# Expert products of two more slots in three parts, their casts on VectorE, and the second half's slots one place later

### What is the reference?

```python
# layer 0: one of three small GELU networks per sample, residual, layer norm
# layer 1: layer norm, norm over tokens, style (gamma, beta) per sample, then
probs = softmax(h_flat @ router_w)
gates, idx = top_k(probs, 2); gates = gates / gates.sum(-1)
hid = relu(einsum('nd,edf->nef', h_flat, exp_w1) + exp_b1)   # e: 8 experts, f: 512
eout = einsum('nef,efd->ned', hid, exp_w2) + exp_b2
y = einsum('ned,ne->nd', eout, combine)                      # every expert, gated
x = x + y
# layer 2: adapter of width 32 with weights picked by domain, residual, layer norm
# layer 3: rotation of feature pairs by cos/sin of theta and phi, per sample
```

### What does the change do?

The slots are reordered so that the second half of samples begins at the seventh slot. Units 4 to 7 (experts 2 and 3 for the first half) are made in three parts; VectorE casts their high part from the float32 ReLU. The high and low weight casts are moved to fit, those of expert 0's second matrix are added, and the rotation rows, the gate copy with the sine, and a constant row are placed elsewhere.

```diff
-SLOTS = ((0, 4, 0), (0, 4, 1), (0, 4, 2), (0, 4, 3), (0, 4, 4), (4, 8, 0), (4, 8, 1), (0, 4, 5), (4, 8, 2), (0, 4, 6),
+SLOTS = ((0, 4, 0), (0, 4, 1), (0, 4, 2), (0, 4, 3), (0, 4, 4), (0, 4, 5), (4, 8, 0), (4, 8, 1), (4, 8, 2), (0, 4, 6),
          (4, 8, 3), (0, 4, 7), (4, 8, 4), (4, 8, 5), (4, 6, 6), (4, 6, 7), (6, 8, 6), (6, 8, 7))
-SECOND = (1, 5, 2, 3, 6, 7, 4)
+SECOND = (2, 3, 0, 1, 4, 5, 6, 7)
...
+CAST_UNITS = (4, 5, 6, 7)
...
 def split_unit(u):
 
-    return FIRST_SPLIT <= u < LAST_SPLIT
+    return u in CAST_UNITS or FIRST_SPLIT <= u < LAST_SPLIT
...
             store_gates(1)
             for s in range(FIRST_OF_SECOND, NS):
                 load_gates(s)
-                if s == FIRST_OF_SECOND + 3:
+                if s == FIRST_OF_SECOND + 6:
                     spread_rotation()
 
             sp.wait_ge(res_ready[0], 1)
...
             inverse_root(n1, 4, 8)
             inverse_root(n2, 4, 8)
             add_out(0)
+            add_out(1)
             inverse_root(n3, 4, 8)
-            for s in range(1, 4):
-                add_out(s)
+            add_out(2)
+            add_out(3)
             pick_adapters()
+            pool.wait_ge(adapt_picked, NB)
+            V.memset(gT[A:A + 1, :], 1.0).then_inc(gT_one, 1)
             for s in range(4, LAST_SUMMED):
                 if s != LAST_OF_FIRST:
                     add_out(s)
...
                     else:
                         act.wait_ge(hid_used, USE_END[u - NHID])
                 ins = A_(chunk(hid, n), src, ACT.Relu, bias=b)
-                if split_unit(u):
+                if split_unit(u) and u not in CAST_UNITS:
                     if split_unit(u - NBUF):
                         act.wait_ge(hid_used, USE_END[u - NBUF])
                     ins = A_(chunk(hidh, n), src, ACT.Relu, bias=b)
...
                     first_high(2)
                     styled(1)
                     first_high(3)
+                    second_high(2)
+                    second_high(3)
                     gate_exp(0)
                 if u == 2:
                     first_high(4)
...
                 if u == 7:
                     first_sum(1)
                 if u == 8:
+                    first_high(5)
+                    second_high(0)
+                if u == 9:
                     styled(2)
                     second_high(1)
-                if u == 9:
-                    first_high(5)
                 if u == 10:
+                    second_high(4)
+                if u == 11:
                     gate_exp(1)
                     second_high(5)
-                if u == 11:
-                    second_high(2)
+                if u == 13:
                     turned_gates(1)
                     act.wait_ge(ang_set, 1)
                     A_(trig[:], ang[:], ACT.Sin).then_inc(trig_done, 1)
-                if u == 13:
-                    second_high(3)
-                if u == 14:
+                if u == 16:
+                    adapter_rows(0)
                     first_high(6)
+                if u == 17:
                     second_high(6)
-                if u == 16:
+                if u == 18:
                     first_high(7)
                     second_high(7)
-                    adapter_rows(0)
-                if u == 17:
-                    second_high(4)
-                if u == 18:
                     adapter_rows(1)
                 if u == 20:
                     bring_in(ACT.Gelu)
...
                 dve.wait_ge(hid_f, USE_END[u])
                 if split_unit(u - NBUF):
                     dve.wait_ge(hid_used, USE_END[u - NBUF])
+                if u in CAST_UNITS:
+                    V.tensor_copy(hidh[u % NBUF][:], hid[u % NHID]).then_inc(cast_ready, 1)
+                    dve.wait_ge(cast_ready, CAST_UNITS.index(u) + 1)
                 V.tensor_tensor(hidl[u % NBUF][:], hid[u % NHID], hidh[u % NBUF][:].bitcast(F32),
                                 ALU.subtract).then_inc(hid_lo, 1)
 
...
             V.tensor_tensor(adapt_w[0:A, :, A], adapt_w[0:A, :, A], ws("emb", A), ALU.add).then_inc(adapt_in, 1)
             first_low(2)
             split_styled(1)
+            second_low(2)
+            second_low(3)
             best_logits(0)
             combine(0)
             q2 = first_stats(2)
...
             second_rows(2, q2)
             q2 = second_stats(2)
             first_low(4)
+            split_hidden(4)
             dve.wait_ge(inv_ready, q2)
             V.scalar_tensor_tensor(nmr[:, gs[1]], n2.mv[:, gs[1], 0], -1.0, n2.inv[:, gs[1]],
                                    ALU.mult, ALU.mult).then_inc(nmr_ready, 1)
             gate_out(0)
+            split_hidden(5)
             gate_out(1)
+            split_hidden(6)
+            split_hidden(7)
             q2 = turned_stats(2)
+            first_low(5)
             style_factors(2, q2)
             gate_out(2)
+            second_low(0)
             split_styled(2)
+            gate_out(3)
             best_logits(1)
+            second_low(1)
             combine(1)
-            second_low(1)
-            first_low(5)
-            second_low(5)
-            gate_out(3)
             domains()
             centered_up()
             reduced_angles()
-            V.memset(gT[A:A + 1, :], 1.0).then_inc(gT_one, 1)
-            second_low(2)
+            split_hidden(12)
             gate_out(4)
             for u in range(FIRST_SPLIT, LAST_SPLIT):
-                split_hidden(u)
+                if u > FIRST_SPLIT:
+                    split_hidden(u)
                 if u % 2 == 1:
                     s = (u - 3) // 2
                     gate_out(s)
                     if s == LAST_OF_FIRST:
                         add_gated(s)
-                if u == 14:
+                if u == 22:
                     rotation_rows()
-                    second_low(3)
-                if u == 15:
+                if u == 16:
                     first_low(6)
+                if u == 17:
+                    second_low(4)
+                    second_low(5)
                     second_low(6)
-                if u == 17:
+                if u == 19:
                     first_low(7)
                     second_low(7)
-                if u == 19:
-                    second_low(4)
             dve.wait_ge(rot_done, 16)
             root = last_stats(0, 4, 1)
             gate_out(NS - 5)
...
                 else:
                     if n == 0:
                         pe.wait_ge(ld_first[1], 16)
-                    if s == 2 and c == 0:
+                    if s == 4 and c == 0:
                         pe.wait_ge(ld_rest[1], 16)
                     pe.wait_ge(hid_f, n + 1)
                     M(o, w2raw[:, e, cs], chunk(hid, n), start=first, stop=last).then_inc(hid_used, 1)
...
                     to_features(2)
                     pe.wait_ge(combT_ready, 1)
                     start_sum(1)
-                if n == 28:
+                if n == 30:
                     route(1)
-                if n == 31:
+                if n == 34:
                     pe.wait_ge(x2T_init, 2)
                     turn_gates(1)
                 if n == 38:
```

More of the change, by code:

```diff
@@ L105, in split_unit @@
 def split_unit(u):
-    return FIRST_SPLIT <= u < LAST_SPLIT
+    return u in CAST_UNITS or FIRST_SPLIT <= u < LAST_SPLIT
 def splits_until(u):
-    return min(max(u - FIRST_SPLIT + 1, 0), LAST_SPLIT - FIRST_SPLIT)
+    return sum(split_unit(v) for v in range(u + 1))
 def build(nc, x_feat, cols, ints, angles, w_l0, w_small, rows, w1, w2, consts, out):
@@ L348, in build @@
         w2_lo = sem("w2_lo")
+        cast_ready = sem("cast_ready")
         hid_mm = sem("hid_mm")
```

### What did one profiled run look like?

How to read it: one execution, slowest core, us unless ns; L and a number is a source line. 1 busy time by engine, 2 the same in 40 slices (tenths; PEclk the granted TensorE clock), 3 DMA queues, 4 the chain that set the end, 5 groups by cost and what they waited for, 6 DMA issues and landing times.

```text
span 141.7 us, 2179 instructions
## 1 busy us (share of the span) xinstructions
PE 135.0 (95%) x670; PEld 104.5 (74%) x670; DVE 91.2 (64%) x295; ACT 98.7 (70%) x186; POOL 26.7 (19%) x43
## 2 busy tenths in 40 slices
PE   6999999999999999999999999999999999999950
PEld 6987878889988464666577777888888688997540
DVE  0398599876994044399877989483575534961673
ACT  3566999943839536658899999999998672565010
POOL 0032122110215005202363022020220002500210
PEclk9999999999999999999999999999999999999995
DMA  4799930000047503311847199934434205260011
GB/s 110 264 416 443 434 151 0 2 0 0 5 108 232 109 0 60 60 31 36 224 122 128 24 243 262 297 90 77 99 75 85 37 0 85 67 149 0 2 37 37
DMA packets 7419, 16.30 MB, mean 115 GB/s; under 512 B 1224, under 2 KB 2400, under 8 KB 7024
## 3 DMA queue, kind: packets, MB, share of 16 engines
q1 hardware_dynamic: 5104, 12.41, 26.6%
q0 software_dynamic: 1872, 3.41, 13.7%
q10 hardware_dynamic: 432, 0.35, 0.8%
HBM read 12.18 MB, written 0.57 MB: 90 GB/s over the span
## 4 chain that ended last, share of the span: by engine, by line
PE 76%; issue 9%; DVE 7%; POOL 4%; ACT 1%; DVEq 0%; POOLq 0%; ACTq 0%
PE bank L1283 11%; PE bank L1257 9%; PE bank L1261 8%; PE bank L1258 8%; PE bank L1274 6%; PE bank L1275 5%; PE bank L1276 5%; PE bank L1200 4%; POOL n_inv L476 3%; PE bank L1156 3%; PE bank L1148 2%; PE bank L1287 2%; PE bank L1295 2%; PE bank L1302 2%; PE bank L1177 1%
## 5 line engine op out<-in xcount | busy, mean ns | idle before, releaser
L624 ACT ACTIVATE w2m<-bank,wsm 128x512 f32<-128x512 f32 (+1 forms) x60 | 35.2, 609 | 10.4 <-PE bank L1261 9.5
L1257 PE MATMUL bank<-hsh,w1h 128*128 128x512 f32 (+1 forms) x80 | 35.1, 439 | 0.4 <-DVE hsh L865 0.4
L1261 PE MATMUL bank<-hsl,w1h 128*128 128x512 f32 (+1 forms) x80 | 28.0, 350 | 0.0
L1258 PE MATMUL bank<-hsh,w1l 128*128 128x512 f32 (+1 forms) x80 | 28.0, 350 | 0.0
L1283 PE MATMUL bank<-w2m,w2raw 128*128 128x256 f32 (+1 forms) x72 | 24.3, 451 | 0.0
L958 DVE TENSOR_TENSOR hidl<-w2m,hidh 128x1024 fp32r<-128x1024 f32 x12 | 14.7, 1223 | 14.2 <-ACT hidh L628 14.2
L628 ACT ACTIVATE hidh<-bank,wsm 128x512 fp32r<-128x512 f32 x32 | 22.1, 692 | 0.0
L1257 PEld LDWEIGHTS bank<-hsh,w1h 128*128 128x128 f32 x80 | 15.1, 188 | 6.6 <-issue 3.8
L476 POOL TENSOR_TENSOR n_inv<-n_v,expo 128x2 f32<-128x2 f32 (+1 forms) x12 | 10.1, 845 | 51.5 <-DVE n_v L804 51.5
L1258 PEld LDWEIGHTS bank<-hsh,w1l 128*128 128x128 f32 x80 | 15.1, 189 | 4.1 <-issue 2.4
L1261 PEld LDWEIGHTS bank<-hsl,w1h 128*128 128x128 f32 x80 | 15.1, 188 | 2.5 <-DVE hsl L867 0.4
(11 more groups left out here) (166 smaller groups left out, 213.5 us busy)
## 6 DMA issues: line engine op xcount, KB each, us to landing
xb<-gates_all SPq DMA_DIRECT2D x7, 256.0 KB, 3.7
cg<-gates_all SPq DMA_DIRECT2D x7, 256.0 KB, 4.0
branch<-z POOLq DMA_DIRECT2D x7, 256.0 KB, 4.2
w1raw<-w SPq DMA_DIRECT2D x1, 1536.0 KB, 10.8
w2raw<-w SPq DMA_DIRECT2D x1, 1536.0 KB, 13.8
branch<-x POOLq DMA_DIRECT2D x6, 256.0 KB, 3.7
rot<-rot_all SPq DMA_DIRECT2D x1, 1536.0 KB, 7.7
w1raw<-w SPq DMA_DIRECT2D x1, 512.0 KB, 6.4
```

The lines of the kernel that those rows point to most:

```text
L624: ins = A_(chunk(hid, n), src, ACT.Relu, bias=b)
L1257: M(o, w1h[w][:, cs], high, start=True, stop=False)
L1258: M(o, w1l[w][:, cs], high, start=False, stop=False)
L1261: M(o, w1h[w][:, cs], low, start=False, stop=True).then_inc(hid_mm, 1)
```

### How fast was the old version?

| what | before |
|---|---|
| median of three runs | 143.79 us (143.67 to 143.92) |
| profiled execution | 143.54 us, span 141.7 us |
| TensorE busy | 135.0 us, 95% |
| ScalarE busy | 98.7 us, 70% |
| VectorE busy | 91.2 us, 64% |
| GpSimd busy | 26.7 us, 19% |

### What did the forecast say?

TensorE was taken to bound the kernel: 1.3 us of cheaper products and a 0.4 us wait go, 1.7 us in all, less a new 0.5 us wait: net 1.2 us off, 142.6 us, range 141.8 to 144.0 us.

### What happened to the run time?

The kernel now needs 1.2% less time.

The changed kernel takes 142.25 us, median of six runs (141.82 to 142.78), beside 143.73 us for the kernel before (143.40 to 144.23). The ratio is 0.988 with a 95% interval of 0.9853 to 0.9907: faster by 1.2%. The profiled execution took 142.38 us, with a span of 140.6 us.

A forecast was written before the change was run, and what follows sets the result against it.

The forecast's parts named there:

- What bounds: Where the change acts, TensorE sets the time: busy for 95% of the span, its first expert product waiting 0.4 us in all.
- The products: Second-layer chunks of units 4 to 7: three parts take 0.70 us against 0.86 us raw; eight chunks save about 1.3 us.
- The wait of the second half: TensorE's 0.4 us wait for the second half's styled activations goes, as its first slot comes one place later.
- The new wait: TensorE comes for the third split unit at 49.4 us, VectorE has it ready near 49.9 us: 0.5 us added.
- The way to the other side: In the split stretch ScalarE's ReLUs fall behind, TensorE waits some 2 us: 144.6 us; slower was given 0.15.

### Why was the prediction right in direction and near in size?

- **What bounds.** The prediction took TensorE as the limit and summed its work and waits. That held: from the first expert product that is 512 columns wide (near 40 us) to the adapter, TensorE was busy for 70.97 of 71.38 us before and for 69.32 of 69.69 us after. From that product to the end of the kernel it was 101.60 us before and 99.94 us after. The main cause of the gain is two things together on TensorE: eight cheaper second-layer chunks, and a second half that comes a slot later and is no longer waited for. With the new slot order and the moved casts and rows, but raw products, this stretch took 100.76 us (kernel 142.78 us), with the split products in the old order 101.14 us (kernel 143.32 us), with both 99.94 us (kernel 142.25 us).
- **The products.** The prediction set 0.16 us for a chunk, 1.3 us in all. With the third unit's high part written by ScalarE, so that TensorE waited nowhere between the first whole-width expert product and the transposes of the second half's features, the five chunks there took 10.79 - 9.92 = 0.87 us less, 0.174 us each; eight of them make 1.39 us. A raw chunk holds TensorE for 0.86 us, the three parts for 0.69 us. The Trainium skill's page "FP8 and Floating Point Precision", section "TensorE Precision Notes", says that a true FP32 product makes four passes through the array. The trace comes near it: 0.86 us is 3.7 times the 0.23 us that one part takes, and three parts save 0.17 us.
- **The wait of the second half: the term that was mis-sized.** The prediction took its price to be the 0.4 us of idle time that the profile lists. Its real price was 0.84 us: 2.41 us between two raw outputs that are 1.57 us apart where nothing waits. Behind the listed idle time came a second, unlisted wait for the low half of the activations, whose product started at 57.64 us, 0.06 us after VectorE had ended that half; and behind the two stops the next products started 0.31 and 0.34 us later instead of 0.23 us. These 0.44 us are nearly all of the difference between the 1.2 us that was forecast and the 1.66 us that the stages gave; the other misses cancel.
- **The new wait.** The prediction counted 0.5 us for the third of VectorE's splits, from two durations and the order of the queue. The trace has 0.68 us between two products instead of 0.23 us, so 0.45 us, and 0.08 us more to the next one; with the high part of the third unit written by ScalarE instead of VectorE the stretch up to the transposes took 9.92 us instead of 10.45 us, 0.53 us less, and the kernel 141.61 us. The prediction took the five second-layer outputs ahead of the transposes for a row; in the trace a chunk of the first layer stands behind the first of them, and the fifth is the one that waits, as forecast. VectorE's cast of 1024 columns was estimated at 0.7 us and took 0.69 us.
- **The two parts meet at the second half's first slot.** The prediction added them up and did not say this. With the old slot order the cheaper products only brought TensorE sooner to the second half's first slot: that wait grew from 0.4 to 1.2 us and the stretch from the transposes to the late split outputs took 21.22 us instead of 20.97 us. With the late slot the same products shortened that stretch from 20.03 to 19.51 us. That the parts are worth more together over the whole kernel is not shown: alone they took 1.00 and 0.46 us off the medians, together 1.48 us.
- **The way to the other side.** The prediction feared that ScalarE, with the gate copy and the sine inside the split stretch, would fall behind by some 2 us. It did not: ScalarE had the gate copy and the sine from 70.4 to 72.5 us, and TensorE's products kept their spacing of 0.23 us until 73.9 us. The stretch from the late split outputs to the adapter lost 0.11 us, for two reasons that the prediction did not have, and that they nearly cancel is luck. With the split products in the old order it was 0.34 us shorter (39.28 us instead of 39.62 us), which fits the two weight casts that had moved out of it. With the new order and the other moves it was 0.45 us longer than that (39.73 us). A delay is seen there: 0.25 us at 103.6 us and 0.11 us at the next product, where VectorE had just ended the rotation rows and then the split that TensorE needed. The three kernels with the moved rotation rows all show it (0.48 to 0.49 us between the two starts), the two with the rows in their old place do not; but those three also share the new slot order, and no run separates the two.

The sum from the traces: 1.39 us of products, 0.84 us of the second half's wait and 0.09 us of a small gap ahead of the late outputs that is gone too, less 0.53 us of the new wait and 0.14 us given back behind the first of the late split outputs, is 1.65 us; the stages show 1.66 us, the medians 1.48 us, the ratio 1.7 us.

### What carries over to other kernels?

Where the full engine is given cheaper work, look at the next thing that it waits for: here the saving ahead of a wait on a chain of other engines was lost to that wait, until the consumer moved back as well. Price a wait by the distance between the starts of the same two instructions with and without it, and not by the idle time that the list shows. When spare engine time takes over a cast, count when each piece is ready against when it is asked for; one piece in a burst can be late though the total fits.

### What did the runs show of the hardware?

- After a stop TensorE's next product starts were 0.31 us apart instead of 0.23 us (57.01 to 57.32 us before the change, 50.34 to 50.65 us after it), so these stops cost about 0.08 us more than their length. The same spacing stands behind small products where no idle time is listed, as behind the transposes (51.90 to 52.22 us after the change), so that the stop is what sets it is not shown.
- VectorE's cast of 1024 columns took 0.69 us, and the subtraction of as many 1.23 us, both from float32. The Trainium skill's page "VectorE: DVE Perf Modes", section "The perf-mode tier table (the rule you actually need)", lets a float32 copy in SBUF run at twice the rate of a float32 operation on two tensors; the trace comes near that, at 0.69 beside 1.23 us, 1.8 times. A high part by copy and a low part by subtraction cost VectorE 1.9 us a unit here.
- The stretch ahead of the first whole-width expert product ended between 39.94 and 40.76 us in the five profiles. The changed kernel and the two variants of it that differ only behind that point (raw products again, or the third high part by ScalarE) reached it at 40.66, 39.94 and 40.25 us, so spans of single executions that differ by less than 0.7 us say little here. Of the stages cut at the same instructions, the last, which has the same counts of instructions in all five, took 30.18 to 30.25 us.
